# Masked Gram logits on one core: the last 26 triples in seven pieces, and straight code in place of the loops

## The chip, the core and the metric

The kernel runs on one core of a Trainium2 chip. The metric is the device time of one execution in microseconds (us). A core has five engines with instruction streams of their own: PE (TensorE, matrix products), DVE (VectorE), ACT (ScalarE), POOL (GpSimd) and SP (SyncE, which only issues transfers here). They meet through semaphores: an instruction may wait until a semaphore has a value, and raise one when it is done. PE reads SBUF and writes PSUM; transfers between device memory and SBUF run on 16 DMA engines.

## The reference

`x` is 2048 x 40 x 128 in fp32, `W` is 40 x 40. For each of the 2048 batches the kernel computes one number:

```python
mask = triu(ones(F, F), k=1)
gram = einsum('bfd,bgd->bfg', x, x)
logit = einsum('bfg,fg->b', gram, W * mask)     # out: [2048, 1]
```

The same number is the sum over g and d of `x[b,g,d] * y[b,g,d]`, where `y[b] = (W * mask)^T x[b]`. So no Gram matrix is formed: one matrix product, one elementwise product and one sum are enough.

## The kernel before

Three batches (a triple) stand side by side on 120 lanes, 40 rows each, and W * mask stands three times on the diagonal of a 120 x 120 matrix `weights`. 2048 batches are 682 triples and a rest of two batches. A group is 16 triples, a step is half of a group (8 triples, 512 KB with the lanes that are loaded beside the 120), a matrix product takes 4 triples (512 columns).

For each step SP loads `x_ring` (line 120; six groups of room; a load of a group waits until the group six earlier is multiplied). A load of 128 lanes takes every other triple of a turn of 32 triples; 8 of its lanes are not used. PE multiplies with `weights` into one of three PSUM buffers `y` (line 189), DVE multiplies `y` with `x_ring` into `products` (line 241, semaphore `multiplied`). The sum along D is shared: ACT sums 9 triples of a group, one instruction each (line 304), POOL adds the halves of the other 7 (line 168), and DVE sums those halves (line 245), one group later. The sums go into columns of `lane_sums`. Every 96 columns PE adds up the lanes of each batch (line 206, into `totals`).

42 groups go this way. PE's and SP's code is written out straight; DVE's, ACT's and POOL's are six groups of straight code, then a loop of six rounds with six groups each. What is left is 10 triples and the rest: 11 columns in three pieces of 4, 4 and 3, loaded on 120 lanes into `x_end` (lines 131 and 135), multiplied (189, 286), and summed by ACT (two, two, one), by POOL with DVE (two of each of the first two pieces) and by DVE alone (two of the last). A last product adds up the lanes of the last 107 columns (line 232), DVE copies it (297), SP and ACT store it (142, 329).

Of the kernel before, what the change touches and what calls it, by code (L numbers as in the profile page):

```python
# [5 lines left out]
def masked_gram_logit_kernel(nc: bass.Bass, x: bass.AP, w: bass.AP, out: bass.AP):  # L6

# [13 lines left out]
    LANES = K * F  # L21
    TRIPLES = B // K
    REST = B - K * TRIPLES
    BANK = 512
    STEPS = 2
    G = 4 * BANK // D
    STEP = G // STEPS
    PIECE = BANK // D
# [5 lines left out]
    END = TRIPLES - GROUPS * G  # L34
    ENDW = END + 1
    HEADS = [(a, a + PIECE) for a in range(0, G, PIECE)]
    ENDS = [(a, min(a + PIECE, ENDW)) for a in range(0, ENDW, PIECE)]
    ON_ACT = 9

    END_ON_ACT = [2] * (len(ENDS) - 1) + [1]  # L40
    SHARED = [i for i, (a, b) in enumerate(ENDS) if END_ON_ACT[i] < b - a]
    BUFS = 3
    WARM = 10
    SUMS = TRIPLES + 1
    BULK = GROUPS * G
    CHUNK_GROUPS = 6
    CHUNK = CHUNK_GROUPS * G
    EARLY = GROUPS // CHUNK_GROUPS - 1
    LAST = SUMS - EARLY * CHUNK
    ALL_LANES = 128  # L50
    TURN = 2 * G
    assert REST and ROUNDS > 1 and SHARED[-1] == len(ENDS) - 1 and FIRST % 2 == 0
    assert GROUPS % CHUNK_GROUPS == 0 and LAST <= 128 and len(ENDS) <= BUFS

# [4 lines left out]

    ctx = ExitStack()  # L60
    with ctx:
        def sb(name, shape):
            return ctx.enter_context(nc.sbuf_tensor(name, shape, fp32))

# [7 lines left out]
        x_end = sb("x_end", [LANES, ENDW, D])  # L72
        products = sb("products", [LANES, PRODS, G, D])
        end_products = sb("end_products", [LANES, ENDW, D])
# [5 lines left out]
        y = ctx.enter_context(nc.psum_tensor("y", [LANES, BUFS, STEP, D], fp32))  # L80
        totals = ctx.enter_context(nc.psum_tensor("totals", [CHUNK, EARLY, K], fp32))
        end_totals = ctx.enter_context(nc.psum_tensor("end_totals", [LAST, K], fp32))


        y_end = [y[:, (GROUPS * STEPS + i) % BUFS, 0:b - a, :] for i, (a, b) in enumerate(ENDS)]

# [18 lines left out]
        end_halved = sem("end_halved")  # L105
# [7 lines left out]
        @block.sync  # L113
        def _(sp):
            def load(slot, turn, odd):
                first_row = (turn * TURN + odd) * LANES
                rows = x_rows[first_row:first_row + TURN * LANES, :]
                by_lane = rows.rearrange("(g p) d -> p g d", p=2 * LANES)
                for k in range(STEPS):
                    sp.dma_start(x_ring[:, slot, k * STEP:(k + 1) * STEP, :],  # L120
                                 by_lane[0:ALL_LANES, k * STEP:(k + 1) * STEP, :])\
                      .then_inc(x_loaded[slot][k], 16)


            for g in range(GROUPS):
                if g >= RING:
                    sp.wait_ge(multiplied, (g - RING + 1) * STEPS)
                load(g % RING, g // 2, g % 2)
# [6 lines left out]
            sp.dma_start(x_end[0:REST * F, END, :], x_rest).then_inc(end_loaded[-1], 16)  # L135

            sp.wait_ge(logits_ready, 1)
            sp.dma_start(out[0:EARLY * CHUNK * K, :].rearrange("(c p k) o -> p c (k o)", c=EARLY, k=K),
                         logits[:, :, :]).then_inc(stored, 16)

            sp.wait_ge(logits_ready, 2)
            sp.dma_start(out[EARLY * CHUNK * K:TRIPLES * K, :].rearrange("(p n) o -> p (n o)", n=K),
                         end_logits[0:LAST - 1, :]).then_inc(stored, 16)
            sp.wait_ge(stored, 48)

        @block.gpsimd
        def _(pool):

# [8 lines left out]
            pool.memset(x_end[:, END, :], 0.0).then_inc(end_cleared, 1)  # L157

# [7 lines left out]
            def halve(prods):  # L166

                return nc.gpsimd.tensor_tensor(prods[:, :, 0:D // 2], prods[:, :, 0:D // 2], prods[:, :, D // 2:D],  # L168
                                               ALU.add)

            for g in range(FIRST):
                pool.wait_ge(multiplied, (g + 1) * STEPS)
                halve(products[:, g % PRODS, ON_ACT:G, :]).then_inc(halved, 1)
            with pool.Fori(0, ROUNDS) as r:  # L174
                for i in range(RING):
                    g = FIRST + i
                    pool.wait_ge(multiplied, (r * RING + g + 1) * STEPS)  # L177
                    halve(products[:, g % PRODS, ON_ACT:G, :]).then_inc(halved, 1)

            for i in SHARED[:-1]:  # L180
                a, b = ENDS[i][0] + END_ON_ACT[i], ENDS[i][1]
                pool.wait_ge(end_multiplied, i + 1)
                halve(end_products[:, a:b, :]).then_inc(end_halved, 1)

        @block.tensor
        def _(pe):
            def columns(into, moving):

                return nc.tensor.matmul(into, weights[:, :], moving, start=True, stop=True)  # L189

            def group(g):
                for a, b in HEADS:
                    step = g * STEPS + a // STEP
                    if a % STEP == 0:
                        pe.wait_ge(x_loaded[g % RING][a // STEP], 16 * (g // RING + 1))
                    if a % STEP == 0 and step >= BUFS:

                        pe.wait_ge(multiplied, step - BUFS + 1)
                    last = columns(y[:, step % BUFS, a % STEP:a % STEP + PIECE, :], x_ring[0:LANES, g % RING, a:b, :])
                    if b % STEP == 0:  # L200
                        last.then_inc(y_ready, 1)

            def chunk_totals(c):
                pe.wait_ge(act_summed, (c + 1) * CHUNK_GROUPS)
                pe.wait_ge(dve_summed, (c + 1) * CHUNK_GROUPS)
                return nc.tensor.matmul(totals[:, c, :], lane_sums[:, c * CHUNK:(c + 1) * CHUNK], batch_ones[:, :],  # L206
                                        start=True, stop=True)


# [5 lines left out]
            for g in range(GROUPS):  # L215
                group(g)

                done, lag = divmod(g - CHUNK_GROUPS - 2, CHUNK_GROUPS)
                if lag == 0 and 0 <= done < EARLY:
                    sums = chunk_totals(done)  # L220
                    if done == EARLY - 1:
                        sums.then_inc(totals_ready, 1)
            for i, (a, b) in enumerate(ENDS):
                pe.wait_ge(end_loaded[i], 16 if b <= END else 32)
                pe.wait_ge(multiplied, GROUPS * STEPS + i - BUFS + 1)
                columns(y_end[i], x_end[:, a:b, :]).then_inc(end_y_ready, 1)
# [4 lines left out]
            pe.wait_ge(end_dve_summed, len(SHARED))  # L231
# [4 lines left out]
        def _(dve):  # L236
            def multiply(g, ready_before):
                for k in range(STEPS):
                    a, b = k * STEP, (k + 1) * STEP
                    dve.wait_ge(y_ready, ready_before + k + 1)  # L240
                    nc.vector.tensor_tensor(products[:, g % PRODS, a:b, :], y[:, (g * STEPS + k) % BUFS, :, :],  # L241
                                            x_ring[0:LANES, g % RING, a:b, :], ALU.mult).then_inc(multiplied, 1)

            def sum_halves(prod, turn, odd):
                nc.vector.tensor_reduce(lane_sums[:, bass.ds(turn * TURN + odd + 2 * ON_ACT, G - ON_ACT, 2)],  # L245
                                        products[:, prod, ON_ACT:G, 0:D // 2], AX.X, ALU.add)\
                  .then_inc(dve_summed, 1)

            def end_share(i):
                if i == SHARED[-1]:  # L250

                    dve.wait_ge(end_multiplied, len(ENDS))
                else:
                    dve.wait_ge(end_halved, SHARED.index(i) + 1)
                width = D if i == SHARED[-1] else D // 2
                a, b = ENDS[i][0] + END_ON_ACT[i], ENDS[i][1]
                nc.vector.tensor_reduce(lane_sums[:, GROUPS * G + a:GROUPS * G + b], end_products[:, a:b, 0:width],  # L257
                                        AX.X, ALU.add).then_inc(end_dve_summed, 1)
# [7 lines left out]
            for g in range(FIRST):  # L266
                if g >= PRODS:

                    dve.wait_ge(act_summed, g - PRODS + 1)
                    dve.wait_ge(dve_summed, g - PRODS + 1)  # L270
                multiply(g, g * STEPS)
                if g >= 1:

                    dve.wait_ge(halved, g)
                    sum_halves((g - 1) % PRODS, (g - 1) // 2, (g - 1) % 2)
            with dve.Fori(0, ROUNDS) as r:
                for i in range(RING):
                    g = FIRST + i
                    dve.wait_ge(act_summed, r * RING + g - PRODS + 1)
                    dve.wait_ge(dve_summed, r * RING + g - PRODS + 1)  # L280
                    multiply(g, (r * RING + g) * STEPS)
                    dve.wait_ge(halved, r * RING + g)
# [67 lines left out]
```

## Time and profile before

| | |
|---|---|
| runs | 169.37, 169.98, 169.98 us; median 169.98 us |
| the profiled execution | 169.33 us, of which the span from its first to its last instruction is 167.6 us |
| TensorE clock granted | 0.993 of full speed over the span |
| moved | 44.8 MB; 286 to 296 GB/s in all but one of the slices between 4 and 155 us |
| DMA engines | at nine tenths or more from 4 to 155 us |

The profile is one execution. Its times are us from the first instruction; an engine is busy while an instruction of its own works, and a row of a timeline has its start, its duration, and in brackets how long the engine had been idle and what ended that. Durations of DVE overlap: the next instruction starts before the one before has written its last value. PE's weight loads (PEld) run beside its products, and a PEld row that waits for a transfer is the start of a step.

### The profile page before, as it was taken

What the parts mean: (1) busy time and instruction counts of PE and PEld (TensorE: products, weight loads), DVE (VectorE), ACT (ScalarE), POOL (GpSimd) and SP (SyncE); (2) the same over time, 40 slices, a digit from 0 to 9 for tenths busy, and PEclk for the clock granted to TensorE, in tenths of its full rate; (3) what the DMA queues carried; (4) which work ended last, traced back from release to release, by engine and by line L of the source; (5) the groups of instructions that cost most, each with busy time, mean ns of one, the idle gap of its engine ahead of it and who ended that gap; (6) DMA issues with size and microseconds to landing.
All of it is one profiled execution on the core that took longest, in us unless ns stands there. A gap on an engine that the chain in (4) does not pass through costs nothing.

```text
span 167.6 us, 2555 instructions
## 1 busy us (share of the span) xinstructions
PE 157.5 (94%) x376; PEld 62.7 (37%) x376; DVE 127.9 (76%) x136; ACT 118.4 (71%) x767; POOL 50.1 (30%) x55
## 2 busy tenths in 40 slices
PE   7699999999799999999999999999999999999860
PEld 7444444434233343333333334433334333333320
DVE  0068788887678888778888778888878888877792
ACT  3066788867857876677777677788677878668662
POOL 3013223422222343222343222234322234322230
PEclk9999999999999999999999999999999999999997
DMA  4999999999999999999999999999999999999700
GB/s 132 290 290 290 290 291 290 290 290 291 292 272 296 289 292 288 291 288 292 288 290 290 292 286 286 288 291 290 290 290 290 288 290 290 292 291 286 139 0 2
DMA packets 89560, 44.81 MB, mean 267 GB/s; under 512 B 2257, under 2 KB 89553, under 8 KB 89553
## 3 DMA queue, kind: packets, MB, share of 16 engines
q1 hardware_dynamic: 89401, 44.71, 110.8%
q8 instruction: 3, 0.05, 0.1%
q10 hardware_dynamic: 152, 0.02, 0.1%
q14 instruction: 4, 0.03, 0.1%
HBM read 44.71 MB, written 0.01 MB: 267 GB/s over the span
## 4 chain that ended last, share of the span: by engine, by line
issue 59%; POOL 22%; PE 11%; DMA 3%; DVE 2%; POOLq 1%; ACTq 1%; DVEq 0%
POOL products L168 22%; PE y L189 10%; DMA w_lanes<-in_L_rec_W_dram 3%; DVE products L241 1%; POOLq L177 1%; DVE end_products L286 1%; ACTq L317 1%; DVE lane_sums L257 0%; DVE lane_sums L245 0%; POOLq L174 0%; PE end_totals L232 0%; DVE weights L263 0%; DVE end_logits L297 0%; DVE logits L292 0%; DVEq L262 0%
## 5 line engine op out<-in xcount | busy, mean ns | idle before, releaser
L189 PE MATMUL y<-x_ring,weights 120*120 120x512 f32 x336 | 150.6, 607 | 3.5 <-DMA x_ring<-in_r_x_dram 2.1
L304 ACT ACTIVATE products<-products 120x128 f32<-120x128 f32 x378 | 111.2, 295 | 42.4 <-DVE products L241 42.4
L241 DVE TENSOR_TENSOR products<-y,x_ring 120x1024 f32<-120x1024 f32 x84 | 102.9, 1225 | 30.3 <-PE y L189 29.1
L189 PEld LDWEIGHTS y<-x_ring,weights 120*120 120x120 f32 x336 | 55.9, 182 | 93.0 <-issue 46.4
L168 POOL TENSOR_TENSOR products<-products 120x448 f32<-120x448 f32 x42 | 47.7, 1136 | 111.9 <-DVE products L241 111.9
L304 ACT ACTIVATION_READ_ACCUMULATOR products<-products (+1 forms) x378 | 70.6, 187 | 0.0
L245 DVE TENSOR_REDUCE lane_sums<-products 120x448 f32 (+1 forms) x42 | 25.6, 609 | 0.1
L212 PE MATMUL y<-zeros 120*120 120x128 f32 x20 | 4.2, 397 | 1.1 <-DVE zeros L260 1.1
L212 PEld LDWEIGHTS y<-zeros 120*120 120x120 f32 x20 | 4.0, 298 | 1.1 <-DVE zeros L260 1.1
L263 DVE TENSOR_TENSOR weights<-w_lanes,mask 120x120 f32<-120x120 f32 x1 | 0.3, 284 | 5.3 <-DMA w_lanes<-in_L_rec_W_dram 5.3
L206 PEld LDWEIGHTS totals<-batch_ones,lane_sums 120*96 120x96 f32 x12 | 2.0, 163 | 3.1 <-issue 3.1
L232 PE MATMUL end_totals<-batch_ones,lane_sums 120*107 120x3 f32 x2 | 0.3, 230 | 2.8 <-DVE lane_sums L257 2.8
L304 ACT ACT_TABLE_LOAD x1 | 1.3, 1283 | 2.2 <-issue 2.2
L189 PE MATMUL y<-x_end,weights 120*120 120x512 f32 (+1 forms) x6 | 2.5, 557 | 0.0
L304 ACT ACTIVATE end_products<-end_products 120x128 f32<-120x128 f32 x5 | 1.5, 302 | 1.3 <-DVE end_products L286 1.3
L286 DVE TENSOR_TENSOR end_products<-y,x_end 120x512 f32<-120x512 f32 (+1 forms) x3 | 1.9, 633 | 0.0
L189 PEld LDWEIGHTS y<-x_end,weights 120*120 120x120 f32 x6 | 1.1, 182 | 1.5 <-issue 1.5
L232 PEld LDWEIGHTS end_totals<-batch_ones,lane_sums 120*107 120x107 f32 x2 | 0.3, 170 | 3.4 <-issue 3.4
L206 PE MATMUL totals<-batch_ones,lane_sums 120*96 120x3 f32 x12 | 1.5, 196 | 0.0
L168 POOL TENSOR_TENSOR end_products<-end_products 120x128 f32<-120x128 f32 x2 | 0.9, 454 | 1.0 <-DVE end_products L286 1.0
L304 ACT ACTIVATION_READ_ACCUMULATOR end_products<-end_products 120x1 f32 x5 | 0.9, 186 | 0.0
L257 DVE TENSOR_REDUCE lane_sums<-end_products 120x2 f32<-120x128 f32 (+1 forms) x3 | 0.9, 318 | 0.0
(14 smaller groups left out, 2.4 us busy)
## 6 DMA issues: line engine op xcount, KB each, us to landing
x_ring<-in_r_x_dram SPq DMA_DIRECT2D x84, 512.0 KB, 7.3
x_end<-in_r_x_dram SPq DMA_DIRECT2D x2, 240.0 KB, 6.5
x_end<-in_r_x_dram SPq DMA_DIRECT2D x1, 120.0 KB, 4.2
w_lanes<-in_L_rec_W_dram ACTq DMA_DIRECT2D x3, 6.2 KB
x_end<-in_r_x_dram SPq DMA_DIRECT2D x1, 40.0 KB, 4.9
out_dram<-logits SPq DMA_DIRECT2D x1, 6.8 KB
out_dram<-end_logits SPq DMA_DIRECT2D x1, 1.2 KB
out_dram<-end_logits ACTq DMA_DIRECT2D x1, 0.0 KB
```

What stands on the lines that cost most here:

```text
L168: return nc.gpsimd.tensor_tensor(prods[:, :, 0:D // 2], prods[:, :, 0:D // 2], prods[:, :, D // 2:D], ALU.add)
L177: pool.wait_ge(multiplied, (r * RING + g + 1) * STEPS)
L189: return nc.tensor.matmul(into, weights[:, :], moving, start=True, stop=True)
L206: return nc.tensor.matmul(totals[:, c, :], lane_sums[:, c * CHUNK:(c + 1) * CHUNK], batch_ones[:, :], start=True, stop=True)
L212: nc.tensor.matmul(y[:, 1, 0, :], zeros[:, 0:LANES], zeros[:, :], start=True, stop=True)
L232: nc.tensor.matmul(end_totals[:, :], lane_sums[:, EARLY * CHUNK:SUMS], batch_ones[:, :], start=True, stop=True).then_inc(totals_ready, 1)
L241: nc.vector.tensor_tensor(products[:, g % PRODS, a:b, :], y[:, (g * STEPS + k) % BUFS, :, :], x_ring[0:LANES, g % RING, a:b, :], ALU.mult) ...
L245: nc.vector.tensor_reduce(lane_sums[:, bass.ds(turn * TURN + odd + 2 * ON_ACT, G - ON_ACT, 2)], products[:, prod, ON_ACT:G, 0:D // 2], AX. ...
L257: nc.vector.tensor_reduce(lane_sums[:, GROUPS * G + a:GROUPS * G + b], end_products[:, a:b, 0:width], AX.X, ALU.add).then_inc(end_dve_summ ...
L286: nc.vector.tensor_tensor(end_products[:, a:b, :], y_end[i], x_end[:, a:b, :], ALU.mult).then_inc(end_multiplied, 1)
L304: last = nc.scalar.activation(prods[:, j, :], prods[:, j, :], ACT.Copy, accum_out=lane_sums[:, bass.ds(first_sum + j * apart, 1)])
L317: act.dma_start(w_lanes[k * F:(k + 1) * F, :], w).then_inc(w_loaded, 16)
```

## The change

Groups are 41 now. The last 26 triples are six pieces of four triples and one of two with the rest beside it. The six pieces are loaded on 128 lanes, as the steps are, each with a semaphore of its own; they follow the last step on SP without a wait. In each of the seven, DVE multiplies and then sums one triple (two in the last) over the full width, after a wait for its own product; ACT sums the others, three of each of the first six. POOL has no part in them.

DVE's sum of a group's halves stands between the two products of the next group, not behind them. The early totals are 6 x 95 columns in place of 6 x 96, the last 113 in place of 107, and DVE copies the early ones ahead of the pieces. The loops of DVE, ACT and POOL are written out.

```diff
-    FIRST = RING
-    ROUNDS = (TRIPLES // G - FIRST) // RING
-    GROUPS = FIRST + ROUNDS * RING
-    ENDS = [(a, min(a + PIECE, ENDW)) for a in range(0, ENDW, PIECE)]
-    END_ON_ACT = [2] * (len(ENDS) - 1) + [1]
+    GROUPS = TRIPLES // TURN * 2 - 1
+    TAIL = GROUPS // 2 * TURN
+    ENDS = [(TAIL + 1 + i * 2 * PIECE, PIECE, 2) for i in range(G // PIECE)]
+    ENDS += [(TAIL + TURN, PIECE, 2), (TAIL + TURN + 1, PIECE, 2)]
+    LAST_TRIPLES = TRIPLES - TAIL - TURN - 2 * PIECE
+    ENDS += [(TRIPLES - LAST_TRIPLES, LAST_TRIPLES, 1)]
+    END_ON_ACT = [3] * (len(ENDS) - 1) + [1]
+    LAST = 112 + 1
+    CHUNK = (SUMS - LAST) // EARLY
...
-            for i, (a, b) in enumerate(ENDS):
-                b = min(b, END)
-                sp.dma_start(x_end[:, a:b, :], x_triples[:, GROUPS * G + a:GROUPS * G + b, :])\
-                  .then_inc(end_loaded[i], 16)
+            for i, (first, n, apart) in enumerate(ENDS[:-1]):
+                sp.dma_start(x_end[:, i, 0:n, :], wide(first, n)).then_inc(end_loaded[i], 16)
...
-            with dve.Fori(0, ROUNDS) as r:
-                for i in range(RING):
...
+            for g in range(GROUPS):
                 if g >= PRODS:
                     dve.wait_ge(act_summed, g - PRODS + 1)
                     dve.wait_ge(dve_summed, g - PRODS + 1)
-                multiply(g, g * STEPS)
+                multiply(g, 0)
                 if g >= 1:
+                    sum_halves(g - 1)
+                multiply(g, 1)
+            dve.wait_ge(totals_ready, 1)
+            nc.vector.tensor_copy(logits[:, :, :], totals[:, :, :]).then_inc(logits_ready, 1)
+            for i, n in enumerate(END_SUMS):
                 dve.wait_ge(end_y_ready, i + 1)
+                nc.vector.tensor_tensor(end_products[:, i, 0:n, :], y_end[i], x_end[0:LANES, i, 0:n, :],
                                         ALU.mult).then_inc(end_multiplied, 1)
                 if i == 0:
+                    sum_halves(GROUPS - 1)
+                first, _, apart = ENDS[i]
+                a = END_ON_ACT[i]
+                dve.wait_ge(end_multiplied, i + 1)
+                nc.vector.tensor_reduce(lane_sums[:, bass.ds(first + a * apart, n - a, apart)],
+                                        end_products[:, i, a:n, :], AX.X, ALU.add).then_inc(end_dve_summed, 1)
```

DVE's order at the end of the program, before: the loop's branch, then the three pieces (`end_products`), with the sum of the last group's halves (L245) and the copy of the early totals (L292) behind the first.

```order
L276 COMPARE_AND_BRANCH
L286 TENSOR_TENSOR end_products<-y,x_end 120x512 [waits end_y_ready]
L245 TENSOR_REDUCE lane_sums<-products 120x7 [waits halved]
L292 COPY logits<-totals 96x18 [waits totals_ready]
L286 TENSOR_TENSOR end_products<-y,x_end 120x512 [waits end_y_ready]
L257 TENSOR_REDUCE lane_sums<-end_products 120x2 [waits end_halved]
L286 TENSOR_TENSOR end_products<-y,x_end 120x384 [waits end_y_ready]
L257 TENSOR_REDUCE lane_sums<-end_products 120x2 [waits end_halved]
L257 TENSOR_REDUCE lane_sums<-end_products 120x2 [waits end_multiplied]
L297 COPY end_logits<-end_totals 107x3 [waits totals_ready]
```

DVE's order of the change, from the first product of the last group (L218) to the second of the seven pieces (L246, L253).

```order
L218 TENSOR_TENSOR products<-y,x_ring 120x1024 [waits y_ready,dve_summed,act_summed]
L224 TENSOR_REDUCE lane_sums<-products 120x7 [waits halved]
L218 TENSOR_TENSOR products<-y,x_ring 120x1024 [waits y_ready]
L243 COPY logits<-totals 95x18 [waits totals_ready]
L246 TENSOR_TENSOR end_products<-y,x_end 120x512 [waits end_y_ready]
L224 TENSOR_REDUCE lane_sums<-products 120x7 [waits halved]
L253 TENSOR_REDUCE lane_sums<-end_products 120x1 [waits end_multiplied]
L246 TENSOR_TENSOR end_products<-y,x_end 120x512 [waits end_y_ready]
L253 TENSOR_REDUCE lane_sums<-end_products 120x1 [waits end_multiplied]
```

The sum of halves has moved between two products, the copy ahead of the pieces, and each piece is a product and a sum that waits for it. Four more such pairs of 120x512 follow, and one of 120x384 with a sum of two.

ACT's order inside the loop before: the last instructions of a round, with the loop's branch and the three pieces' sums behind it.

```order
L304 ISA [waits multiplied]
L304 ACTIVATE products,lane_sums<-products 120x128
L321 REGISTER_ALU
L321 COMPARE_AND_BRANCH
L304 ACTIVATE end_products,lane_sums<-end_products 120x128 [waits end_multiplied]
L304 ACTIVATE end_products,lane_sums<-end_products 120x128
L304 ACTIVATE end_products,lane_sums<-end_products 120x128 [waits end_multiplied]
```

ACT's order of the change at the same place, the last group's sums and those of the first two pieces.

```order
L262 ACTIVATE products,lane_sums<-products 120x128 [waits multiplied] x2
L262 ACTIVATE products,lane_sums<-products 120x128 x7
L262 ACTIVATE products,lane_sums<-products 120x128 [waits multiplied]
L262 ACTIVATE end_products,lane_sums<-end_products 120x128 [waits end_multiplied]
L262 ACTIVATE end_products,lane_sums<-end_products 120x128 x2
L262 ACTIVATE end_products,lane_sums<-end_products 120x128 [waits end_multiplied]
L262 ACTIVATE end_products,lane_sums<-end_products 120x128 x2
```

There is no branch and no register to set between the sums; the same sums stand one by one, 41 x 9 and 19.

## Rows read from the trace of the kernel before

**Rows 1.** Page, part 1: busy us, share of the span, instructions
```profile
PE 157.5 (94%) x376; PEld 62.7 (37%) x376; DVE 127.9 (76%) x136; ACT 118.4 (71%) x767; POOL 50.1 (30%) x55
```
**Rows 2.** Waits: us in total, times, longest us
```profile
PEld y L189 <- DMA x_ring<-in_r_x_dram: 44.8, 68, 1.8
```
**Rows 3.** Timeline, PEld: start us, us, engine, line, operation, idle before
```profile
127.46 0.28 PEld L189 LDWEIGHTS y<-x_ring,weights 120*120 120x120 f32 x2 [0.57 <-DMA x_ring<-in_r_x_dram]
...
145.40 0.28 PEld L189 LDWEIGHTS y<-x_ring,weights 120*120 120x120 f32 x2 [0.67 <-DMA x_ring<-in_r_x_dram]
...
150.78 0.28 PEld L189 LDWEIGHTS y<-x_ring,weights 120*120 120x120 f32 x2 [0.60 <-DMA x_ring<-in_r_x_dram]
153.16 0.28 PEld L189 LDWEIGHTS y<-x_ring,weights 120*120 120x120 f32 x2 [1.24 <-DMA x_ring<-in_r_x_dram]
154.97 0.28 PEld L189 LDWEIGHTS y<-x_ring,weights 120*120 120x120 f32 x2 [0.66 <-DMA x_ring<-in_r_x_dram]
157.47 0.28 PEld L189 LDWEIGHTS y<-x_ring,weights 120*120 120x120 f32 x2 [1.36 <-DMA x_ring<-in_r_x_dram]
```
**Rows 4.** Page, part 3: DMA queues, packets, MB, share of 16 engines
```profile
q8 instruction: 3, 0.05, 0.1%
...
q14 instruction: 4, 0.03, 0.1%
```
**Rows 5.** DMA queues from 149.0 to 149.5 us
```profile
q8 instruction: 1, 0.02, 15.0%
```
**Rows 6.** DMA queues from 141.5 to 142.0 us
```profile
q14 instruction: 1, 0.01, 5.5%
```
**Rows 7.** Timeline, DVE at the end
```profile
155.18 1.23 DVE L241 TENSOR_TENSOR products<-y,x_ring 120x1024 f32<-120x1024 f32 x1 [1.16 <-PE y L189]
...
159.48 1.23 DVE L241 TENSOR_TENSOR products<-y,x_ring 120x1024 f32<-120x1024 f32 x1 [1.27 <-PE y L189]
160.62 0.61 DVE L245 TENSOR_REDUCE lane_sums<-products 120x448 f32 x1
161.15 0.68 DVE L286 TENSOR_TENSOR end_products<-y,x_end 120x512 f32<-120x512 f32 x1
161.95 0.62 DVE L245 TENSOR_REDUCE lane_sums<-products 120x7 f32<-120x448 f32 x1
...
162.57 0.68 DVE L286 TENSOR_TENSOR end_products<-y,x_end 120x512 f32<-120x512 f32 x1
163.16 0.27 DVE L257 TENSOR_REDUCE lane_sums<-end_products 120x2 f32<-120x128 f32 x1
163.36 0.54 DVE L286 TENSOR_TENSOR end_products<-y,x_end 120x384 f32<-120x384 f32 x1
163.82 0.60 DVE L257 TENSOR_REDUCE lane_sums<-end_products 120x2 f32<-120x128 f32 x2
```
**Rows 8.** Timeline, POOL, ACT and PEld at the end
```profile
160.79 1.13 POOL L168 TENSOR_TENSOR products<-products 120x448 f32<-120x448 f32 x1 [3.18 <-DVE products L241]
...
161.87 0.31 ACT L304 ACTIVATE end_products<-end_products 120x128 f32<-120x128 f32 x1 [0.63 <-DVE end_products L286]
...
162.18 0.29 ACT L304 ACTIVATE end_products<-end_products 120x128 f32<-120x128 f32 x1
...
164.56 0.26 PEld L232 LDWEIGHTS end_totals<-batch_ones,lane_sums 120*107 120x107 f32 x2 [3.38 <-issue]
```
**Rows 9.** Timeline, SP's queue: the loads of the end
```profile
151.28 3.52 SPq L131 DMA_DIRECT2D x_end<-in_r_x_dram  x3
```
**Rows 10.** Page, part 6: transfers, KB each, us from issue to landing
```profile
x_end<-in_r_x_dram SPq DMA_DIRECT2D x2, 240.0 KB, 6.5
```
**Rows 11.** Windows: length, engines' busy us, PEclk, DMA share, GB/s
```profile
165.80:166.00 0.20, 0.00 (x0) 0.00 (x0) 0.00 (x0) 0.00 (x0) 0.00 (x0) 0.50 0.06 1
166.00:166.20 0.20, 0.00 (x0) 0.00 (x0) 0.00 (x0) 0.00 (x0) 0.00 (x0) 0.50 0.19 4
166.20:166.40 0.20, 0.00 (x0) 0.00 (x0) 0.00 (x0) 0.00 (x0) 0.00 (x0) 0.50 0.05 1
```

More of the change, by code:

```diff
@@ L58, in masked_gram_logit_kernel, with wide, first_triple @@
     x_rest = x[K * TRIPLES:B, :, :].rearrange("b f d -> (b f) d")
+    def wide(first, triples):
+        rows = x_rows[first * LANES:(first + 2 * triples) * LANES, :]
+        return rows.rearrange("(g p) d -> p g d", p=2 * LANES)[0:ALL_LANES, :, :]
+    def first_triple(g):
+        return g // 2 * TURN + g % 2
     ctx = ExitStack()
@@ L63, in sb, with ps @@
             return ctx.enter_context(nc.sbuf_tensor(name, shape, fp32))
+        def ps(name, shape):
+            return ctx.enter_context(nc.psum_tensor(name, shape, fp32))
         def sem(name):
@@ L79, in masked_gram_logit_kernel @@
         end_logits = sb("end_logits", [LAST, K])
[L80 to L85, printed above, removed]
+        y = ps("y", [LANES, BUFS, STEP, D])
+        totals = ps("totals", [CHUNK, EARLY, K])
+        end_totals = ps("end_totals", [LAST, K])
+        y_end = [y[:, (GROUPS * STEPS + i) % BUFS, 0:n, :] for i, n in enumerate(END_SUMS)]
         zeros_ready = sem("zeros_ready")
@@ L104, in masked_gram_logit_kernel @@
         end_act_summed = sem("end_act_summed")
-        end_halved = sem("end_halved")
         end_dve_summed = sem("end_dve_summed")
@@ L114, in _ @@
         def _(sp):
[L115 to L122, printed above, removed]
             for g in range(GROUPS):
@@ L164, in _ @@
                                base=F, pattern=[[F, K]], channel_multiplier=-1).then_inc(ones_ready, 1)
[L166 to L171, printed above, removed]
+            for g in range(GROUPS):
                 pool.wait_ge(multiplied, (g + 1) * STEPS)
-                halve(products[:, g % PRODS, ON_ACT:G, :]).then_inc(halved, 1)
-            with pool.Fori(0, ROUNDS) as r:
-                for i in range(RING):
[L176 to L183, printed above, removed]
+                prods = products[:, g % PRODS, ON_ACT:G, :]
+                pool.tensor_tensor(prods[:, :, 0:D // 2], prods[:, :, 0:D // 2], prods[:, :, D // 2:D],
+                                   ALU.add).then_inc(halved, 1)
         @block.tensor
@@ L189, in columns @@
                 return nc.tensor.matmul(into, weights[:, :], moving, start=True, stop=True)
[L191 to L201, printed above, removed]
             def chunk_totals(c):
-                pe.wait_ge(act_summed, (c + 1) * CHUNK_GROUPS)
-                pe.wait_ge(dve_summed, (c + 1) * CHUNK_GROUPS)
+                groups = -(-(c + 1) * CHUNK // TURN) * 2
+                pe.wait_ge(act_summed, groups)
+                pe.wait_ge(dve_summed, groups)
                 return nc.tensor.matmul(totals[:, c, :], lane_sums[:, c * CHUNK:(c + 1) * CHUNK], batch_ones[:, :],
                                         start=True, stop=True)
+            chunk_behind = {-(-(c + 1) * CHUNK // TURN) * 2 + 1: c for c in range(EARLY)}
             pe.wait_ge(zeros_ready, 1)
@@ L215, in _ @@
             for g in range(GROUPS):
[L216 to L226, printed above, removed]
+                for k in range(STEPS):
+                    step = g * STEPS + k
+                    pe.wait_ge(x_loaded[g % RING][k], 16 * (g // RING + 1))
+                    if step >= BUFS:
+                        pe.wait_ge(multiplied, step - BUFS + 1)
+                    for a in range(0, STEP, PIECE):
+                        last = columns(y[:, step % BUFS, a:a + PIECE, :],
+                                       x_ring[0:LANES, g % RING, k * STEP + a:k * STEP + a + PIECE, :])
+                    last.then_inc(y_ready, 1)
+                if g in chunk_behind:
+                    c = chunk_behind[g]
+                    last = chunk_totals(c)
+                    if c == EARLY - 1:
+                        last.then_inc(totals_ready, 1)
+            for i, n in enumerate(END_SUMS):
+                pe.wait_ge(end_loaded[i], 16 if i < len(ENDS) - 1 else 32)
+                if i < BUFS:
+                    pe.wait_ge(multiplied, GROUPS * STEPS + i - BUFS + 1)
+                else:
+                    pe.wait_ge(end_multiplied, i - BUFS + 1)
+                columns(y_end[i], x_end[0:LANES, i, 0:n, :]).then_inc(end_y_ready, 1)
             pe.wait_ge(act_summed, GROUPS)
@@ L236, in _, with multiply, sum_halves @@
         def _(dve):
[L237 to L246, printed above, removed]
-                  .then_inc(dve_summed, 1)
[L249 to L258, printed above, removed]
+            def multiply(g, k):
+                step = g * STEPS + k
+                dve.wait_ge(y_ready, step + 1)
+                nc.vector.tensor_tensor(products[:, g % PRODS, k * STEP:(k + 1) * STEP, :], y[:, step % BUFS, :, :],
+                                        x_ring[0:LANES, g % RING, k * STEP:(k + 1) * STEP, :],
+                                        ALU.mult).then_inc(multiplied, 1)
+            def sum_halves(g):
+                dve.wait_ge(halved, g + 1)
+                nc.vector.tensor_reduce(lane_sums[:, bass.ds(first_triple(g) + 2 * ON_ACT, G - ON_ACT, 2)],
+                                        products[:, g % PRODS, ON_ACT:G, 0:D // 2], AX.X, ALU.add)\
+                  .then_inc(dve_summed, 1)
             nc.vector.memset(zeros[:, :], 0.0).then_inc(zeros_ready, 1)
@@ L265, in _ @@
                                     mask[:, :].rearrange("l (c f) -> l c f", c=K), ALU.mult).then_inc(weights_ready, 1)
-            for g in range(FIRST):
+            for g in range(GROUPS):
                 if g >= PRODS:
@@ L300, in _, with sums @@
         def _(act):
[L301 removed]
+            def sums(prods, triples, first, apart):
                 for j in range(triples):
                     last = nc.scalar.activation(prods[:, j, :], prods[:, j, :], ACT.Copy,
[L305 removed]
+                                                accum_out=lane_sums[:, bass.ds(first + j * apart, 1)])
                 return last
[L308 to L314 removed]
             for k in range(K):
                 act.dma_start(w_lanes[k * F:(k + 1) * F, :], w).then_inc(w_loaded, 16)
[L319 to L325 removed]
+            for g in range(GROUPS):
+                act.wait_ge(multiplied, g * STEPS + 1)
+                sums(products[:, g % PRODS, 0:STEP, :], STEP, first_triple(g), 2)
+                act.wait_ge(multiplied, g * STEPS + 2)
+                sums(products[:, g % PRODS, STEP:ON_ACT, :], ON_ACT - STEP, first_triple(g) + 2 * STEP, 2)\
+                    .then_inc(act_summed, 1)
+            for i, (first, _, apart) in enumerate(ENDS):
                 act.wait_ge(end_multiplied, i + 1)
[L327 removed]
+                sums(end_products[:, i, :, :], END_ON_ACT[i], first, apart).then_inc(end_act_summed, 1)
             act.wait_ge(logits_ready, 2)
```

78 lines of the change are left out of this document (20 added, 58 removed).

## The prediction

> **What bounds the kernel now.** I read the busy shares first, then the list of waits, then PE's weight loads in order of time, then the end of DVE. PE is busy 94% of the span [rows 1], which looks like the bound, but its loads wait 68 times, 44.8 us in all, for `x_ring` to land [rows 2]. In the long middle the steps start at the pace of the transfers: from 127.46 to 145.40 us there are eleven such starts in the trace, the first and last of which are shown, so 17.94 / 10 = 1.79 us for a step of 512 KB [rows 3], which is the 290 GB/s of the table. A faster DVE, ACT or POOL gains nothing there. The end is another stage: the last step lands at 157.47 [rows 3], DVE's last sum ends at 163.82 + 0.60 = 164.42 [rows 7], PE's total follows at 164.56 [rows 8]. So 6.95 us run after the last step, nearly all of it work of DVE or waits of DVE.
>
> One more thing is read from the step starts. Step 81 (counted from 0) starts 2.38 us after step 80 and step 83 2.50 us after step 82, not 1.79 [rows 3]. A packet of the queue "q8 instruction" runs at 149.0 to 149.5 and takes 15.0% of 16 engines for 0.5 us, so 1.2 us of one engine [rows 5]. It lies ahead of the landing of step 81, which is 0.59 us late. Three such packets with 0.05 MB were moved [rows 4], which is 752 / 3 = 250 instructions for one if they are PE's straight code, 376 + 376 [rows 1]. I take them for code that PE reads as it goes.
>
> **The change part by part.**
>
> *The middle.* DVE's sum of halves now stands between two products. A product holds DVE for 160.62 - 159.48 = 1.14 us, a sum for 161.15 - 160.62 = 0.53 [rows 7]: 1.67 together, under the 1.79 of a step, so the second product still meets its step in time. The halves are ready too: POOL starts 160.79 - 159.48 = 1.31 us after the product's start and takes 1.13 [rows 8], so 2.44 us, and DVE comes to the sum 1.79 + 1.14 = 2.93 us after it. Cost nothing; the cover is 0.12 us a step, and were it gone, PE would still have three PSUM buffers before it stops. The six early totals are off DVE's chain but for their copy, whose 0.09 us (162.57 - 161.95 - 0.53) [rows 7] now lies ahead of the pieces, where DVE waits for POOL anyway.
>
> *The loads.* Before, behind step 81: two steps, 2 x 240 + 120 + 40 KB = 1664 KB; after: 6 x 256 + 120 + 40 = 1696 KB. The 32 KB are 0.11 us at 290 GB/s, on the last pieces. What changes is the grain: step 82 becomes pieces 0 and 1, step 83 pieces 2 and 3, so I put their landings at or before 154.97 and 157.47 [rows 3]; pieces 4 and 5 take the place of the two loads of 240 KB, which are issued from 151.28 in 3.52 us for three [rows 9] and land 6.5 us later [rows 10]: about 158 and 160, an estimate.
>
> *DVE's end, which I take as the new chain.* Anchored at step 81 as before, with the late 153.16: the product of step 81 starts at 155.18 [rows 7]. It holds DVE until 156.32, the copy until 156.41. Product of piece 0 at 156.41. The halves of the last group are ready 1.31 + 1.13 = 2.44 after 155.18, and the sum before started 161.95 - 159.48 = 2.47 after its product, so now at 157.65. It holds DVE for 0.53, the sum of piece 0 for 163.36 - 163.16 = 0.20 [rows 7]: piece 1 starts at 158.38. From there each piece is a product of 0.68 us that has to end, a wait, and a sum that holds DVE for 0.20. What the wait for DVE's own product costs has no row of its own. Below it is 0; above, 0.11, since the last sum before, which waited for its own product too, started at about 164.42 - 0.41 = 164.01 (0.41: the two sums' 0.60 less the 0.19 or 0.20 that the first holds) and that product ended at 163.90 [rows 7]. I take 0.08, as POOL starts 0.08 after the end of a product (160.79 - 160.71) [rows 7, 8]. A piece is then 0.96 us; the bounds are 0.88 and 0.99. Five of them end at 163.18; the last piece is 0.54 + 0.08 + 0.41, to 164.21. Bounds 163.73 and 164.39. Before it was 164.42: -0.21, from -0.69 to -0.03. So seven small pieces on DVE cost almost what the large step and three pieces did; the pieces could end soon after the last landing, but DVE is too slow for that. At piece 5 (162.2) it stands some 2 us behind the landing; that is what hides a late piece.
>
> ACT sums three triples of each piece: 0.31 and twice 0.29 [rows 8] = 0.89, under 0.96. Its last sum starts just behind piece 5's, at about 163.86, and with the read of the sum ends near 164.27, an estimate, so ACT takes part of the gain away: I count -0.15. With POOL idle in the pieces nothing waits for it. The final total loads 113 columns in place of 107, 6/107 of 0.26 us [rows 8]: 0.015, left out.
>
> *The last store.* It has 112 rows in place of 106, 12 bytes each. Before, its packets ran from about 165.9 to 166.3, with 0.19 x 16 = 3 engines busy at most [rows 11], one of which is ACT's little store. So 106 rows ran on two engines, some 0.35 us long. Were the 112 spread over all, it would be under 0.05. Bounds: 0 and -0.45 (the three windows with packets, 0.6 us, less what is idle in them). I take -0.3, since 112 rows can be laid over the engines as evenly as the 128 lanes of a step are. The Trainium skill ("DMA: Bandwidth & Descriptors", section "Why a DMA increments its semaphore by 16 and not by 1") says that such a transfer uses the largest number up to 16 that divides its slowest dimension; for 106 that is 2, which agrees with the windows, for 112 it is 16, which no run here shows yet. By that rule the term is -0.3 as taken.
>
> *Straight code.* ACT runs 767 instructions before [rows 1], but its code is 113 sums, most of them in a loop. After, it is 41 x 9 + 19 = 388 sums, two instructions each: 776. That is some 450 more to be read (550 less the registers that a loop sets). At 0.05 MB for 752 these are 30 KB, two packets. If they ride as q14's four packets did, they cost nothing: one at 141.5 to 142 [rows 6] left the steps up to 145.40 at 1.79. If they ride as q8's, each may cost 0.59. I take 0 and keep +1.2 for the range. The Trainium skill ("Runtime: NRT & Kernel Launch", section "Instruction fetch mechanics") calls a refill mostly hidden; the row of step 81 differs, so a rule that would make this term 0 in any case is not followed.
>
> Sum: -0.15 - 0.3 = -0.45. The profiled execution would take 169.33 - 0.45 = 168.9. The runs' median, 169.98, stands 0.65 above that execution, and by it the sum is 169.5. I forecast **169.4 us**, with 168.9 to 169.9 as this case's own range.
>
> **Rivals.**
> 1. *Faster: the end moves ahead.* If PE's third packet falls behind step 81, the chain starts 0.59 earlier, and if the wait for the own product is near 0, ACT's 0.89 a piece sets the pace and another 0.2 goes. 169.4 - 0.6 to -0.8: 168.7. For it: one instruction more or less on PE moves the packet. Against: PE has as many products, and the packet came at 149, four us ahead of the landing.
> 2. *Slower: ACT's straight code is read through the engine that sets the landing.* Two packets by the time of step 81, 0.59 to 1.2 us each: +1.2 to +2.4, so 170.6 to 171.8, middle 170.9. It decides from 0.45 us of lag on, above which the sum is above zero. For it: q8's packets did just that. Against: q14's did not.
> 3. *Nothing is gained:* the wait costs 0.11, ACT ends last, and the store's time is the answer from memory and not its packets. 169.9.
>
> **How the numbers follow.** Forecast 0.50, rival 1 0.22, rival 2 0.18, rival 3 0.10. The range 168.4 to 170.9 holds the forecast, rivals 1 and 3 and the lower half of rival 2. Faster or slower by over 0.5%, which is 0.85 us and about what a measurement tells from no change, means under 169.1 or above 170.8. Faster: most of rival 1 and a tenth of the forecast, 0.26. Slower: most of rival 2 and nothing else, 0.16. The rest, 0.58, is same.
>
> **What would show it.** In the profile after: steps at 1.79 us; seven pairs on DVE 0.96 us apart with DVE, and not the landing, ahead of each; DVE's last sum 11.05 us behind the start of step 81; packets of the last store within 0.1 us; no packet of code ahead of a late step but PE's three. The prediction is wrong if the pairs are under 0.88 or over 1.0 apart, if DVE waits for PE between them, or if more steps are late than before.

## The result: 1.1 us slower, and the profile after

The changed kernel takes 171.10 us (median of 7 runs, 170.63 to 171.41) against 169.98 us (median of 7). The ratio is 1.007 with a 95% interval of 1.0046 to 1.0093. It is slower by more than the 0.5% that was called measurable, and above the range that was forecast.

The profiled execution takes 171.10 us with a span of 168.6, before 169.33 with 167.6. So two things have to be explained, 1.0 us in the span and 0.77 outside of it (2.50 in place of 1.73). The two profiles are one execution each; over all runs the same two parts are taken apart further down.

The page of the changed kernel, part 3 (packets, MB, share of 16 engines), answers to [rows 4]:

```profile
q8 instruction: 3, 0.05, 0.1%
q14 instruction: 8, 0.07, 0.1%
```

PE's packets are three as before, q14 has eight packets in place of four. The page counts the span alone: a ninth q14 packet runs behind its end. Two of the eight that no other packet of code is near, and the ninth, are shown here, windows 72.0 to 72.5, 123.5 to 124.0 and 170 to 171 us:

```profile
q14 instruction: 1, 0.01, 5.3%
...
q14 instruction: 1, 0.01, 5.3%
...
q14 instruction: 1, 0.01, 3.4%
```

PE's weight loads of the changed kernel, which answer to [rows 3] (start us, us, line, shape, idle before):

```profile
71.34 0.28 PEld L166 LDWEIGHTS y<-x_ring,weights 120*120 120x120 f32 x2 [0.65 <-DMA x_ring<-in_r_x_dram]
73.15 0.28 PEld L166 LDWEIGHTS y<-x_ring,weights 120*120 120x120 f32 x2 [0.67 <-DMA x_ring<-in_r_x_dram]
75.46 0.28 PEld L166 LDWEIGHTS y<-x_ring,weights 120*120 120x120 f32 x2 [1.17 <-DMA x_ring<-in_r_x_dram]
...
124.58 0.28 PEld L166 LDWEIGHTS y<-x_ring,weights 120*120 120x120 f32 x2 [0.73 <-DMA x_ring<-in_r_x_dram]
126.90 0.28 PEld L166 LDWEIGHTS y<-x_ring,weights 120*120 120x120 f32 x2 [1.17 <-DMA x_ring<-in_r_x_dram]
...
154.15 0.28 PEld L166 LDWEIGHTS y<-x_ring,weights 120*120 120x120 f32 x2 [0.63 <-DMA x_ring<-in_r_x_dram]
```

Some 3 us behind each of the two q14 packets a step is 2.31 us behind the one ahead of it, not 1.8: 0.5 us late, with PE waiting for the transfer. Step 81 starts at 154.15, 0.99 us later than in [rows 3].

DVE at the end of the changed kernel, which answers to [rows 7]:

```profile
156.17 1.22 DVE L218 TENSOR_TENSOR products<-y,x_ring 120x1024 f32<-120x1024 f32 x1
157.31 0.16 DVE L243 COPY logits<-totals 95x18 f32<-95x18 f32 x1
157.39 0.68 DVE L246 TENSOR_TENSOR end_products<-y,x_end 120x512 f32<-120x512 f32 x1
158.64 0.62 DVE L224 TENSOR_REDUCE lane_sums<-products 120x7 f32<-120x448 f32 x1 [0.57 <-POOL products L160]
159.18 0.28 DVE L253 TENSOR_REDUCE lane_sums<-end_products 120x1 f32<-120x128 f32 x1
159.37 0.68 DVE L246 TENSOR_TENSOR end_products<-y,x_end 120x512 f32<-120x512 f32 x1
160.09 0.29 DVE L253 TENSOR_REDUCE lane_sums<-end_products 120x1 f32<-120x128 f32 x1
160.29 0.68 DVE L246 TENSOR_TENSOR end_products<-y,x_end 120x512 f32<-120x512 f32 x1
...
163.97 0.55 DVE L246 TENSOR_TENSOR end_products<-y,x_end 120x384 f32<-120x384 f32 x1
164.55 0.42 DVE L253 TENSOR_REDUCE lane_sums<-end_products 120x2 f32<-120x256 f32 x1
```

The pairs are 160.29 - 159.37 = 0.92 us apart (0.96 was forecast; the wait for the own product costs 0.04). DVE's last sum ends 164.97 - 154.15 = 10.82 us behind the start of step 81, where 11.05 was forecast. ACT ends a little later, as forecast:

```profile
164.65 0.29 ACT L262 ACTIVATE end_products<-end_products 120x128 f32<-120x128 f32 x1
164.85 0.19 ACT L262 ACTIVATION_READ_ACCUMULATOR end_products<-end_products 120x1 f32 x1
```

The last store of the changed kernel (length, engines' busy us, PEclk, DMA share, GB/s), to [rows 11]:

```profile
166.60:166.80 0.20, 0.00 (x0) 0.00 (x0) 0.00 (x0) 0.00 (x0) 0.00 (x0) 0.50 0.23 5
166.80:167.00 0.20, 0.00 (x0) 0.00 (x0) 0.00 (x0) 0.00 (x0) 0.00 (x0) 0.50 0.11 2
```

Its packets are packed closer, as forecast; in steps of 0.1 us the share rises to 0.44, seven engines, where it was 0.19, three engines. Yet from the issue at 165.85 to SP's next instruction at 168.2 there are 2.3 us, and before 2.1 (165.13 to 167.2). The store did not get shorter.

So of the span's 1.0 us, step 81 gives +0.99, the work behind it -0.29 (PE's last total is 11.11 us behind step 81, before 11.40), the store some +0.2. At step 13 the changed kernel is already 0.46 us late (29.29 us; before 28.83), ahead of any packet that differs. That does not last: step 25 starts at 51.50 and 51.49, step 36 at 71.34 and 71.30. So all of the 0.99 arises behind step 36, where the first late step shown above stands.

### The profile page after: what moved, and what is told of

It is laid out like the page before. It is cut to its first block, busy times and chain, and to the rows that moved or that the text cites. A ratio compares the mean times of both kernels' runs of the same rounds, so it can differ in the third digit from the quotient of the medians.

```text
span 168.6 us, 1979 instructions
## 1 busy us (share of the span) xinstructions
PE 158.5 (94%) x376; PEld 63.0 (37%) x376; DVE 126.4 (75%) x141; ACT 119.5 (71%) x777; POOL 48.0 (28%) x52
## 4 chain that ended last, share of the span: by engine, by line
PE 57%; DMA 26%; DVE 8%; ACT 3%; issue 2%; POOLq 1%; POOL 1%; ACTq 1%; DVEq 0%; SPq 0%
PE y L166 56%; DMA x_ring<-in_r_x_dram 24%; DVE products L218 6%; ACT end_products L262 3%; DMA w_lanes<-in_L_rec_W_dram 3%; DVE lane_sums L224 1%; POOLq L64 1%; POOL products L160 1%; ACTq L267 1%; DVE end_products L246 0%; PE totals L172 0%; PE end_totals L210 0%; DVEq L217 0%; DVE weights L231 0%; DVE lane_sums L253 0%
## 5 line engine op out<-in xcount | busy, mean ns | idle before, releaser
L166 PE MATMUL y<-x_ring,weights 120*120 120x512 f32 x328 | 147.3, 607 | 3.0 <-DMA x_ring<-in_r_x_dram 2.0
L262 ACT ACTIVATE products<-products 120x128 f32<-120x128 f32 x369 | 108.5, 295 | 42.6 <-DVE products L218 42.6
L218 DVE TENSOR_TENSOR products<-y,x_ring 120x1024 f32<-120x1024 f32 x82 | 100.3, 1223 | 31.7 <-PE y L166 30.4
L262 ACT ACTIVATION_READ_ACCUMULATOR products<-products 120x1 f32 x369 | 68.9, 187 | 0.0
L224 DVE TENSOR_REDUCE lane_sums<-products 120x7 f32<-120x448 f32 x41 | 25.0, 609 | 0.6 <-POOL products L160 0.6
L166 PE MATMUL y<-x_end,weights 120*120 120x512 f32 (+1 forms) x14 | 6.3, 590 | 0.6 <-DVE end_products L246 0.6
L262 ACT ACTIVATE end_products<-end_products 120x128 f32<-120x128 f32 x19 | 5.6, 298 | 0.7 <-DVE end_products L246 0.7
L246 DVE TENSOR_TENSOR end_products<-y,x_end 120x512 f32<-120x512 f32 (+1 forms) x7 | 4.6, 661 | 0.0
L262 ACT ACTIVATION_READ_ACCUMULATOR end_products<-end_products 120x1 f32 x19 | 3.6, 187 | 0.0
L253 DVE TENSOR_REDUCE lane_sums<-end_products 120x1 f32<-120x128 f32 (+1 forms) x7 | 2.1, 304 | 0.2
```

What stands on the lines that cost most here:

```text
L218: nc.vector.tensor_tensor(products[:, g % PRODS, k * STEP:(k + 1) * STEP, :], y[:, step % BUFS, :, :], x_ring[0:LANES, g % RING, k * STEP: ...
L224: nc.vector.tensor_reduce(lane_sums[:, bass.ds(first_triple(g) + 2 * ON_ACT, G - ON_ACT, 2)], products[:, g % PRODS, ON_ACT:G, 0:D // 2], ...
L246: nc.vector.tensor_tensor(end_products[:, i, 0:n, :], y_end[i], x_end[0:LANES, i, 0:n, :], ALU.mult).then_inc(end_multiplied, 1)
L253: nc.vector.tensor_reduce(lane_sums[:, bass.ds(first + a * apart, n - a, apart)], end_products[:, i, a:n, :], AX.X, ALU.add).then_inc(end_ ...
L262: last = nc.scalar.activation(prods[:, j, :], prods[:, j, :], ACT.Copy, accum_out=lane_sums[:, bass.ds(first + j * apart, 1)])
```

## The experiments

Theory A: the straight code is read by packets, and a packet that runs on the DMA engines ahead of a step makes that step land late. Rival B: the store of 112 rows. Rival C: the seven pieces. Rival D: straight code costs on each engine by itself. All ratios are to runs of the kernel before on the same chip, with 95% intervals.

**The change in loops.** POOL's, DVE's and ACT's loops are put back, five groups straight and six rounds of six:

```diff
-            for g in range(GROUPS):
+            for g in range(FIRST):
+                group_sums(g, 0)
+            with act.Fori(0, ROUNDS) as r:
+                for i in range(RING):
+                    group_sums(FIRST + i, r)
```

> The change with the code of DVE, ACT and POOL in loops again (five groups straight, six rounds of six), all else as in the change. Theory A (ACT's straight code is read by packets of q14, and those that ride ahead of a step make it land late by about 0.5 us each): the eight q14 packets of the change go back to four or five, no step is late behind a q14 packet alone, step 81 starts about 0.5 us earlier relative to step 12 (122.5 us apart in place of 123.05), and the time is 0.5 to 1.0 us under the change. Rival B (the last store on 16 engines) and rival C (the seven pieces): nothing of the code matters, same time as the change within 0.3 us.

169.40 us, ratio 0.9987 (0.9968 to 1.0006): the whole loss is gone. Of q14 four packets are left, and no step is late where the change has one:

```profile
71.22 0.28 PEld L175 LDWEIGHTS y<-x_ring,weights 120*120 120x120 f32 x2 [0.67 <-DMA x_ring<-in_r_x_dram]
73.03 0.28 PEld L175 LDWEIGHTS y<-x_ring,weights 120*120 120x120 f32 x2 [0.67 <-DMA x_ring<-in_r_x_dram]
74.83 0.28 PEld L175 LDWEIGHTS y<-x_ring,weights 120*120 120x120 f32 x2 [0.66 <-DMA x_ring<-in_r_x_dram]
...
153.21 0.28 PEld L175 LDWEIGHTS y<-x_ring,weights 120*120 120x120 f32 x2 [0.67 <-DMA x_ring<-in_r_x_dram]
```

It gives back 1.7 us, more than the 0.5 to 1.0 us of theory A.

**Before, straight.** The three loops of the kernel before are written out, nothing else:

```diff
-            with act.Fori(0, ROUNDS) as r:
+            for r in range(ROUNDS):
```

> The kernel before with its three loops written out and nothing else. Theory A: q14 packets go from four to about eight, two or three more steps land late, and the time is 0.5 to 1.0 us above the kernel before. Rivals B and C: same as before within 0.3 us, since store and pieces are those of before.

170.97 us, ratio 1.0084 (1.0055 to 1.0112), with eight q14 packets. This part alone costs as much as the change does; B and C fall as its causes.

**The store, both ways.** In the change 106 rows again, in the kernel before 112:

```diff
-    LAST = 112 + 1
+    LAST = 106 + 1
```
```diff
-    CHUNK = CHUNK_GROUPS * G
+    CHUNK = CHUNK_GROUPS * G - 1
```

> The change with 6 x 96 early totals and 107 last ones, so the last store has 106 rows again. Theory A: same as the change, 0.3 us either way. Rival B (the store of 112 rows takes from issue to landing 2.35 us, that of 106 rows 2.07): 0.3 us under the change, and the end behind DVE's last copy shorter by 0.3. As the prediction had it, 0.3 us above the change.

> The kernel before with 6 x 95 early totals and 113 last ones, so the last store has 112 rows. Rival B: 0.3 us above the kernel before, all of it behind DVE's last copy. Theory A: same as before. As the prediction had it, 0.3 us under the kernel before.

171.11 us (1.0081, 1.0054 to 1.0108), as the change; and 169.79 us (1.0019, 0.9997 to 1.0041), as before or a little above. The medians show the prediction's gain of 0.3 us in neither; the second interval excludes it, the first is too wide to. Whether 112 rows cost up to 0.3 us is not settled.

**Which engine's code.** Of the change in loops, ACT stays in its loop and DVE and POOL are straight; then ACT alone straight; then DVE alone; then POOL alone. Each edit is of this kind:

```diff
-            with dve.Fori(0, ROUNDS) as r:
+            for r in range(ROUNDS):
```

> The change with ACT alone in a loop; DVE and POOL stay straight. Theory A in its narrow form (the packets of 8 KB at 46, 72, 98, 123.5 and 149 us are ACT's: they come every 26 us, in which ACT runs 128 instructions, 18 for each group of 3.6 us): those five go, 169.4 to 169.7 us, as with all three in loops. Rival D (any straight code costs, DVE's and POOL's too): between 169.8 and 170.6.

> The change with ACT's code straight, and DVE and POOL in loops. Theory A in its narrow form: 170.8 to 171.2 us, as the change, with steps late behind 72, 98 and 123.5. Rival D: between 169.8 and 170.6.

> The change with DVE's code straight, and ACT and POOL in loops. Theory A (each packet of code may make a step late; their number decides): four q14 packets as with all in loops, so 169.4 us, ratio to before 0.999. Rival D (DVE's straight code costs by itself, as ACT loop only ran at ratio 1.003): 169.9.

> The change with POOL's code straight, and ACT and DVE in loops. Theory A: 169.4 us, ratio 0.999. Rival D, for POOL: 169.9.

DVE and POOL straight: 169.98 us (1.0027, 1.0013 to 1.0040). ACT straight: 170.38 us (1.0052, 1.0031 to 1.0072). DVE alone: 169.81 us (1.0010, 0.9988 to 1.0033). POOL alone: 169.58 us (0.9994, 0.9972 to 1.0015). By the times theory A in its narrow form fails as the whole account: with ACT alone in a loop the time is 0.3 us above its range, with ACT alone straight 0.4 us under it. Rival D's ranges hold both, and its 169.9 for DVE alone is near; for POOL alone nothing is clear of noise. Span and time of each run tell ACT's cost and DVE's apart (medians, us; SP's code is straight in all):

| kernel | straight | span | time less span |
|---|---|---|---|
| before | PE | 167.8 | 1.74 |
| change in loops | PE | 167.4 | 1.79 |
| POOL alone | PE, POOL | 167.7 | 1.77 |
| DVE alone | PE, DVE | 167.6 | 2.26 |
| DVE and POOL | PE, DVE, POOL | 167.6 | 2.43 |
| ACT alone | PE, ACT | 168.6 | 1.75 |
| the change | all | 168.6 | 2.44 |
| the change with 106 rows | all | 168.6 | 2.51 |
| before, straight | all | 169.05 | 2.11 |

ACT's straight code costs 1.0 to 1.2 us within the span and nothing outside, DVE's 0.4 to 0.7 outside and little within. (Two of the 12 runs of the change in loops, and one of the 12 with POOL alone straight, have 2.3 to 2.4 us outside too, without straight code on DVE; why is open.) In the run with DVE alone straight a packet of code lies behind the end of its span of 167.1 us (window 169 to 170 us), as in the change:

```profile
q14 instruction: 1, 0.01, 3.5%
```

All five profiles with DVE's code straight have such a packet, the nine with a DVE loop none. That the program waits for it is argued, not shown.

**Before, with PE in a loop.** If packets of code delay the loads, PE's own three do too. 30 of its 42 groups go into a loop:

```diff
+            for g in range(FIRST):
+                group(g)
+            with pe.Fori(0, ROUNDS - 1) as r:
+                for i in range(RING):
+                    group(FIRST + i, r)
+            for i in range(RING):
+                group(GROUPS - RING + i)
+                for done in {4: [4, 5], 5: []}.get(i, [i]):
+                    sums = chunk_totals(done)
```

> The kernel before with 30 of PE's 42 groups in a loop (five rounds of six; the six early totals behind the last six groups), all else as before. Theory A for PE's packets of q8: three packets become one or none, the late steps behind them (0.4 to 1.1 us each) go with them, and the time is 0.6 to 1.5 us under the kernel before. Rival E (what costs is ACT's own code, as ACT stands still while it is read; PE's packets are hidden): same as before within 0.3 us.

168.77 us, ratio 0.9957 (0.9931 to 0.9983), with one packet where there were three:

```profile
q14 instruction: 4, 0.03, 0.1%
q8 instruction: 1, 0.02, 0.0%
```

PE's arithmetic and loads are the same, though the early totals have moved too. Rival E forecast no gain, so it fails here. The waits of ACT in the changed kernel (us in total, times, longest us) answer it directly:

```profile
ACT products L262 <- DVE products L218: 42.6, 41, 6.6
ACT L262 <- issue: 2.2, 1, 2.2
ACT end_products L262 <- DVE end_products L246: 0.7, 1, 0.7
```

Apart from the 2.2 us ahead of its first instruction, every wait of ACT that the profile lists is for DVE; none is for its code. What comes late is the steps. In all 14 profiles the first load's packets start 1.9 us into the span. The table gives, lowest to highest, when steps start and how long it is from one to another (us; the kernels of the next part are included):

| profiles | q8 packets | q14 packets | step 36 at | 36 to 40 | 64 to 70 | step 81 at |
|---|---|---|---|---|---|---|
| ACT's code straight (4) | 3 | 8 | 71.24 to 71.39 | 7.78 to 7.94 | 11.21 to 11.36 | 154.01 to 154.47 |
| ACT in a loop, PE straight (8) | 3 | 4 | 71.10 to 71.30 | 7.21 to 7.32 | 10.74 to 10.84 | 153.03 to 153.57 |
| ACT and PE in loops (2) | 1 | 4 | 71.36 to 71.41 | 7.21 to 7.23 | 10.77 to 10.84 | 152.45 to 152.59 |

By step 36 each profile has had three q14 packets and one of q8, and no two are more than 0.31 us apart. ACT's straight code then brings four more, at 72, 98, 123.5 and 149 us. The first runs between steps 36 and 40, which are 0.6 us longer; the third between 64 and 70, which are 0.5 us longer. The stretches with the packets at 98 us (steps 40 to 64, 43.41 to 43.58 us) and at 149 us (70 to 81, 20.18 to 20.62) take no longer with ACT's code straight than without (43.39 to 43.96 and 20.19 to 20.63). So two of the four packets make up the whole 1.0 us at step 81; why these two and not the others stays open. PE's two packets less are 0.8 us at step 81 on the mean, some 0.4 each.

**A version that beats both.** First the change in loops with 106 rows only, then also with DVE's sum of a piece behind the next piece's product, and ACT's share three and two in turn; then PE in a loop too:

```diff
-    END_ON_ACT = [3] * (len(ENDS) - 1) + [1]
+    END_ON_ACT = [3, 2] * (len(ENDS) // 2) + [1]
...
-                if i == 0:
+                if i == 1:
                     sum_halves(GROUPS - 1)
+                if i >= 1:
+                    end_sum(i - 1)
+            end_sum(len(ENDS) - 1)
```

> The change in loops with the store of 106 rows (6 x 96 early totals), the sums of the pieces as in the change. Between the change in loops (ratio 0.9987) and the version with later sums too (0.9898): by the store's 0.35 us, ratio 0.9966, and then the later sums are worth 1.1 us, more than the 0.5 counted for them. If the store is worth more, it is nearer to 0.99.

> The change in loops, with the store of 106 rows, DVE's sum of each piece one product later (so that it waits for no product of its own that has just been issued), and ACT's share of the pieces three and two in turn. Each pair of the change takes 0.92 us on DVE; here 0.59 + 0.20 or 0.33, on ACT 0.89 or 0.60, so PE's 0.86 paces: 7 x 0.06 and the wait for the halves, about 0.5 us, and 0.35 of the store: 168.6 us. If the pace of the pieces is the landing, 0.35 alone: 169.1.

> The kernel with all in loops, store of 106 rows and later sums (167.9 us, 0.9898 of before), and 30 of PE's 41 groups in a loop too. If the 0.8 us that PE's loop took from the kernel before come from packets that no longer run ahead of a step, they add up: 167.1 us, one q8 packet. If the end of that kernel already hides them: 167.9.

With 106 rows: 169.22 us (0.9982, 0.9963 to 1.0001), so the store again shows nothing. With later sums: 167.88 us (0.9898, 0.9879 to 0.9917), 1.4 us from the order of DVE's sums and ACT's share together, where 0.5 was counted. DVE at the end of that kernel:

```profile
156.78 1.28 DVE L271 TENSOR_TENSOR end_products<-y,x_end 120x512 f32<-120x512 f32 x2
...
158.03 0.62 DVE L233 TENSOR_REDUCE lane_sums<-products 120x7 f32<-120x448 f32 x1
158.56 0.28 DVE L266 TENSOR_REDUCE lane_sums<-end_products 120x1 f32<-120x128 f32 x1
158.75 0.68 DVE L271 TENSOR_TENSOR end_products<-y,x_end 120x512 f32<-120x512 f32 x1
159.35 0.41 DVE L266 TENSOR_REDUCE lane_sums<-end_products 120x2 f32<-120x256 f32 x1
159.68 0.68 DVE L271 TENSOR_TENSOR end_products<-y,x_end 120x512 f32<-120x512 f32 x1
160.28 0.28 DVE L266 TENSOR_REDUCE lane_sums<-end_products 120x1 f32<-120x128 f32 x1
160.47 0.68 DVE L271 TENSOR_TENSOR end_products<-y,x_end 120x512 f32<-120x512 f32 x1
```

Two products stand side by side (x2) while POOL still adds halves, where the change idled 0.57 us, and two pieces take 160.47 - 158.75 = 1.72, so 0.86 each, not 0.92. From the product of step 81 to PE's last total there are 7.95 us (155.55 to 163.50) in place of 9.09 (156.17 to 165.26 in the change). With PE's loop: **167.45 us**, ratio 0.9876 (0.9847 to 0.9904), 1.2% under the kernel before. PE's loop seems to gain less there (0.4 us) than on the kernel before (0.8), but the intervals of 0.9898 and 0.9876 overlap, so the size of its gain there is not settled.

Which of the two edits gained the 1.4 us was not tried. The trace of the change suggests that ACT's share had a part: ACT's first sums of the last two full pieces start 0.92 us apart,

```profile
162.84 0.31 ACT L262 ACTIVATE end_products<-end_products 120x128 f32<-120x128 f32 x1
...
163.76 0.31 ACT L262 ACTIVATE end_products<-end_products 120x128 f32<-120x128 f32 x1
```

and three sums take 0.31 + 2 x 0.29 = 0.89 of that. With DVE's order alone ACT would still need 0.89 us a piece, an estimate and not a run.

## Why the prediction was wrong

*Straight code, the step that failed.* The prediction put the term of ACT's straight code at 0, because one q14 packet at 141.5 us had left the steps behind it at 1.79 us. The amount was right (30 KB more; it was four packets of 8 KB, not two of 16). What failed is the inference from one packet to all: some 3 us behind q14's packet at 142 us no step is late in any profile, but ACT's own packets are another matter. They come every 26 us, at 46, 72, 98, 123.5 and 149 us, in all four profiles with ACT's code straight; the last four are in none with ACT in a loop. Behind those of 72 and 123.5 a step is 0.5 us late or more in all four profiles. In the other ten no step is late there. The term is 1.0 us at step 81 and 1.0 to 1.2 in the span, not 0.

That is rival 2 in its mechanism and sign, at a chance of 0.18. That 171.10 lies within its 170.6 to 171.8 is in part luck: it had two packets with 0.59 to 1.2 us each, where it was four, of which two cost 0.5 to 0.6 each; and about 0.7 us of the loss came from elsewhere, outside the span. (The middle of 170.6 to 171.8 is 171.2; the prediction wrote 170.9 and set the top of its range by it.)

The Trainium skill ("Runtime: NRT & Kernel Launch", section "Instruction fetch mechanics") says that crossing into a new block of code costs one tail bump, mostly hidden. PE's packets, 0.05 MB in three, have the size that it gives for a block. The cost was not hidden here, with the DMA engines at nine tenths or more: two PE packets less are worth 0.8 us. No run here has idle DMA engines to compare with.

*DVE's straight code.* The prediction counted no cost for it. It adds 0.4 to 0.7 us behind the last instruction, outside the span, where no view of the kernel before could show it.

*The last store.* -0.3 forecast, nothing found. Three pairs of kernels differ in it alone: 112 rows less 106 are 0.0 us by the medians in the change, +0.2 in the kernel before (by the ratio -0.05 to +0.7), and +0.1 by the ratios in the change in loops. The packets did get closer, but the time went to what comes after them. The Trainium skill's rule ("DMA: Bandwidth & Descriptors", section "Why a DMA increments its semaphore by 16 and not by 1") gives 16 engines for 112 rows and 2 for 106. The trace agrees that they spread, at most seven engines busy at once over 0.1 us in place of three. The error was mine: I took the packets' time for the store's time. From the last packet to SP's next instruction there are 0.9 to 1.3 us in the seven profiles with 106 rows and 1.0 to 1.5 in the seven with 112.

*DVE's end.* Right: 0.92 us a pair (0.96), 10.82 us behind step 81 (11.05), ACT last by a little. Rival C, that the pieces cost, falls with it: the change in loops is as fast as the kernel before. What I did not see is that the order of sums and products, with ACT's share, was worth 1.4 us there.

*The middle.* Right: the sum between the products costs nothing in steps (1.8 us each, and in the change in loops step 81 starts at 153.21, before at 153.16).

## What to carry to other kernels

Where the DMA engines are busy all the time, code is traffic too: count the packets of the instruction queues and look for the late step some microseconds behind each. Write out only what must be; here a loop on ACT, off the path, was worth 1.0 to 1.2 us, and one on PE up to 0.8. Where a product is followed by a sum that waits for it, try the next product between the two. Compare time less span as well as span, and one stage over many profiles rather than one sum over two.

## What the hardware showed that I had not expected

- A packet of 16 KB of PE's code takes 1.2 us of one DMA engine, and each one less brought step 81 some 0.4 us forward. A packet of 8 KB of ACT's code takes 0.4 us of one (5.3% of 16 engines for 0.5 us): of the four that the loops spare, two made the steps 0.5 and 0.6 us later, the other two nothing that shows. At step 81 the delay is still there. DVE's packet at 65.6 to 65.9 us made none late.
- DVE's straight code lengthened the time behind the last instruction from 1.74 to between 2.1 and 2.5 us (medians of five kernels).
- A store of 112 rows on more engines took 2.0 to 2.5 us from issue to SP's next instruction, one of 106 rows 2.1 to 2.4 (seven profiles each): spreading it gained nothing.
- A wait of DVE for its own product cost 0.04 us.
